# Query loads, share loads and projections moved in an eight-layer fusion kernel on one core

## What was changed

`project_heads` reads the tokens in place (the gap column behind each sequence is cleared instead) and its loops are written out. `qbd` is cleared and its first two fills are sent while the projections run. The eight share DMAs and the first four expert weight DMAs are issued on the sync queue inside the layernorm "m_ln". In "f2" the centre tap, with the residual folded in as `pos_w[1] + 1`, is an activation on ScalarE; VectorE keeps the two side taps.

```diff
-def layernorm(nc, core, tag, pieces, gaps=None, units=range(4)):
+def layernorm(nc, core, tag, pieces, gaps=None, units=range(4), fetch=None):
         with nc.Block() as block:
+            if fetch is not None:
+                block.sync(fetch)
...
-def project_heads(nc, core, tag, conv, q_all, k_all, v_all):
+def project_heads(nc, core, tag, conv, q_all, k_all, v_all, cleared, qbd, send_queries):
...
+        source = padded
         if conv:
-            xc = sb("xc", [P, BATCH, SEQ])
-            source = xc[:]
-        else:
-            source = padded
+            source = sb("xc", [P, BATCH, PADSEQ])
         with nc.Block() as block:
+            @block.sync
+            def _(sp):
+                sp.wait_ge(cleared, 2)
+                for n in range(2):
+                    sp.wait_ge(q_sb, pair0 + n + 1)
+                    send_queries(sp, n)
+
             @block.gpsimd
             def _(pool):
-                for s in S2:
-                    pool.memset(xs[s][:], 0.0).then_inc(x_made, 1)
...
-                        pool.tensor_copy(xs[s][:, :, 0:SEQ], source[:, ds(2 * n, 2), 0:SEQ]).then_inc(x_made, 1)
+                if conv:
+                    pool.memset(source[:, :, SEQ:], 0.0).then_inc(middle_made, 1)
+                for s in range(2):
+                    pool.memset(qbd[s][:], 0.0).then_inc(cleared, 1)
 
             @block.tensor
             def _(pe):
-                with pe.Fori(0, PAIRS // SLOTS) as i:
...
-                        x = xs[s][:, :, 0:SEQ]
+                if conv:
+                    pe.wait_ge(middle_made, 2)
+                for n in range(PAIRS):
+                    s = n % 2
+                    if conv and s == 0:
+                        pe.wait_ge(conv_step, n + 2)
...
+                    x = source[:, 2 * n:2 * n + 2, 0:SEQ]
...
             @block.scalar
             def _(act):
+                def centre_tap(i):
+                    batches = slice(4 * i, 4 * i + 4)
+                    act.activation(source[:, batches, 0:SEQ], padded[:, batches, 0:SEQ], ACT.Identity,
+                                   scale=middle[:, 0:1], bias=W[tag + "_pos_b"][:, 0:1]).then_inc(conv_act, 1)
+
+                if conv:
+                    act.wait_ge(middle_made, 2)
+                    centre_tap(0)
+                    centre_tap(1)
...
+                for n in range(PAIRS):
+                    if conv and n % 2 == 0 and n // 2 + 2 < PAIRS // 2:
+                        centre_tap(n // 2 + 2)
+                    act.wait_ge(qk_made, pair0 + n + 1)
...
             @block.vector
             def _(ve):
-                    ve.tensor_scalar(xc[:, batches, :], x, cw[:, 1:2], W[tag + "_pos_b"][:, 0:1], ALU.mult, ALU.add).then_inc(conv_step, 1)
...
-                    ve.tensor_tensor(xc[:, batches, :], xc[:, batches, :], x, ALU.add).then_inc(conv_step, 1)
...
+                def side_taps(i):
...
                 if conv:
+                    ve.tensor_scalar(middle[:], W[tag + "_pos_w"][:, 1:2], 1.0, None, ALU.add).then_inc(middle_made, 1)
+                    side_taps(0)
+                    side_taps(1)
+                for n in range(PAIRS):
+                    if conv and n % 2 == 0 and 2 <= n and n // 2 + 1 < PAIRS // 2:
+                        side_taps(n // 2 + 1)
...
 def dense_attention(nc, core, tag):
...
             @block.sync
             def _(sp):
-                sp.wait_ge(cleared, 2)
-                for two in range(BATCH // 2):
-                    if two >= 2:
-                        sp.wait_ge(s_made, 2 * G * (two - 1))
...
+                for two in range(2, BATCH // 2):
+                    sp.wait_ge(s_made, 2 * G * (two - 1))
+                    send_queries(sp, two)
 
             @block.gpsimd
             def _(pool):
-                for s in range(2):
-                    pool.memset(qbd[s][:], 0.0).then_inc(cleared, 1)
...
 def sparse_attention(nc, core, tag):
...
-                for b in range(BATCH):
-                    if b >= 2:
-                        sp.wait_ge(s_made, G * (b - 1))
...
+                for b in range(2, BATCH):
+                    sp.wait_ge(s_made, G * (b - 1))
+                    send_queries(sp, b)
...
-                for e in range(EXPERTS):
-                    if e >= 2:
-                        sp.wait_ge(down_made, CHUNKS * (e - 1))
...
+                for e in range(2, EXPERTS):
+                    sp.wait_ge(down_made, CHUNKS * (e - 1))
+                    fetch_expert(sp, e)
...
-                    if c == 0:
-                        ve.wait_ge(core.share_in, 16 * (e + 1))
+                    if m == 0:
+                        ve.wait_ge(core.share_in, 16 * EXPERTS)
...
-        with nc.sbuf_tensor("m_share", [P, 8, 1024], F32) as share:
-            with nc.Block() as block:
-                @block.sync
-                def _(sp):
-                    for e in range(8):
-                        sp.dma_start(share[:, e], core.share_dram[e].partition_broadcast(P)).then_inc(core.share_in, 16)
...
+            def fetch(sp):
+                for e in range(2):
+                    fetch_expert(sp, e)
+                for e in range(8):
+                    sp.dma_start(share[:, e], core.share_dram[e].partition_broadcast(P)).then_inc(core.share_in, 16)
+
+            layernorm(nc, core, "m_ln", lambda n: flat_out(n) if n < 4 else rolled_out(n), gaps=rolled[:, 8:, SEQ:], fetch=fetch)
...
-        layernorm(nc, core, "f2_ln", padded_out)
+        layernorm(nc, core, "f2_ln", padded_out, gaps=padded[:, :, SEQ:])
```

More of the change, by code:

```diff
@@ L413, in project_heads @@
     PAIRS = BATCH // 2
-    S2 = range(SLOTS)
     with ExitStack() as ctx:
@@ L418, in project_heads @@
         padded = core.normed[:, 0:BATCH * PADSEQ].rearrange("p (b n) -> p b n", n=PADSEQ)
-        xs = [sb(f"xs{s}", [P, 2, PADSEQ]) for s in S2]
         bqs = sb("bqs", [P, 1])
[L421 to L424, removed]
+        middle = sb("middle", [P, 1])
+        q_ps = [ps(f"q{s}", [P, 512]) for s in range(2)]
+        k_ps = [ps(f"k{s}", [P, 512]) for s in range(2)]
+        v_ps = [ps(f"v{s}", [P, 2, 2, P]) for s in range(2)]
+        bqs_made, middle_made, conv_step, conv_act, qk_made, v_made, q_sb, k_sb, v_sb = core.project_sems
         pair0 = PAIRS * core.projections
@@ new lines, in _ @@
+                if conv:
[4 more added lines that the diff above has]
+                        pe.wait_ge(conv_step, n + 2)
+                    if n >= 2:
+                        pe.wait_ge(q_sb, pair0 + n - 1)
+                        pe.wait_ge(k_sb, pair0 + n - 1)
+                    x = source[:, 2 * n:2 * n + 2, 0:SEQ]
+                    two = lambda t: t[:, 0:N].rearrange("p (b n) -> p b n", n=SEQ)
+                    pe.matmul(two(q_ps[s]), W[tag + "_wq"][:], x, start=True, stop=True)
+                    pe.matmul(two(k_ps[s]), W[tag + "_wk"][:], x, start=True, stop=True).then_inc(qk_made, 1)
+                    if n >= 2:
+                        pe.wait_ge(v_sb, pair0 + n - 1)
+                    for c in range(2):
+                        for f in range(2):
+                            mm = pe.matmul(v_ps[s][0:HALF, c, f], source[:, 2 * n + c, f * HALF:(f + 1) * HALF], W[tag + "_wv"][:],
+                                           start=True, stop=True)
+                    mm.then_inc(v_made, 1)
@@ L470, in _ @@
                 act.activation(bqs[:], W[tag + "_bq"][:], ACT.Copy, scale=SCALE).then_inc(bqs_made, 1)
                 act.wait_ge(bqs_made, one0 + 1)
[L472 to L476, removed]
+                for n in range(PAIRS):
+                    if conv and n % 2 == 0 and n // 2 + 2 < PAIRS // 2:
+                        centre_tap(n // 2 + 2)
+                    act.wait_ge(qk_made, pair0 + n + 1)
+                    act.activation(q_all[:, n * N:(n + 1) * N], q_ps[n % 2][:, 0:N], ACT.Identity, bias=bqs[:, 0:1], scale=SCALE).then_inc(q_sb, 1)
@@ L478, in _ @@
             @block.vector
             def _(ve):
[L480 to L483, removed]
+                def side_taps(i):
                     cw = W[tag + "_pos_w"]
-                    first, batches = ve.snap(4 * i), ds(ve.snap(2 * SLOTS * i), 2 * SLOTS)
-                    x = padded[:, batches, 0:SEQ]
-                    ve.tensor_scalar(xc[:, batches, :], x, cw[:, 1:2], W[tag + "_pos_b"][:, 0:1], ALU.mult, ALU.add).then_inc(conv_step, 1)
[L489 to L495, removed]
-                    ve.tensor_tensor(xc[:, batches, :], xc[:, batches, :], x, ALU.add).then_inc(conv_step, 1)
@@ L498, in leave_products @@
[L498 to L504, removed]
@@ L506, in _ @@
-                if conv:
[L507 to L516, removed]
+                    batches = slice(4 * i, 4 * i + 4)
@@ new lines, in side_taps @@
+                    ve.wait_ge(conv_act, i + 1)
+                    ve.scalar_tensor_tensor(source[:, batches, 1:SEQ], padded[:, batches, 0:SEQ - 1], cw[:, 0:1],
```

(79 more changed lines are left out.)

## The program it belongs to

```python
h = h + dense_attn(layernorm(h))            # "a0": 8 heads of 16, q = x Wq + bq, k = x Wk + bk, v = k
h = h + experts(layernorm(h))               # "m":  8 experts, gelu(x @ w1[e]) @ w2[e], weighted by router shares
h = h + window_mixing(layernorm(h))         # "a1": computed together with the experts
h = h + trig_ffn(layernorm(h))              # "f1"
h = h + decay_retrieval(layernorm(h))       # "a2"
h = h + sparse_attn(layernorm(h))           # "f2"
h = h + wide_attn(layernorm(h))             # "a3"
h = h + gated_expert(layernorm(h))          # "f3"

def sparse_attn(x):
    pos = conv1d(x, pos_w, taps=3, padding=1, per_channel=True)   # along the 141 tokens
    x = x + pos + pos_b
    q, k, v = split(x @ qkv_w.T + qkv_b)                          # 8 heads of 16
    idx = top_k(q k^T * scale, 16); attn = softmax over those 16; return (attn v) @ wo_w.T + wo_b
```

## The kernel as it stood

| | before |
|---|---|
| median of 3 runs (lowest, highest) | 2233.33 us (2232.2, 2236.32) |
| profiled execution: time, span | 2237.93 us, 2236.2 us |
| PE, DVE, ACT busy, share of the span | 73%, 72%, 61% |
| mean granted TensorE clock | 0.891 of full |
| "a0" projections: block begins, last v copy ends | 94.9 us, 129.6 us |
| "a0": clearing of the other buffers on GpSimd (5 `prob`, 2 `vs`) | 2.03 us and 0.99 us |
| "f2" projections: block begins, last v copy ends | 1398.6 us, 1443.8 us |
| "f2": clearing of the other buffers on GpSimd (4 `prob`, 2 `vs`) | 1.64 us and 0.99 us |
| last update of `h` in "a0" ends | 328.9 us |

### Profiler output for the unedited kernel

How to read it: one execution, slowest core, us unless ns; L and a number is a source line. 1 busy time by engine, 2 the same in 40 slices (tenths; PEclk the granted TensorE clock), 3 DMA queues, 4 the chain that set the end, 5 groups by cost and what they waited for, 6 DMA issues and landing times. The chain is left out here.

```text
span 2236.2 us, 43671 instructions
## 1 busy us (share of the span) xinstructions
PE 1638.7 (73%) x14668; PEld 1125.0 (50%) x14668; DVE 1607.0 (72%) x4097; ACT 1358.2 (61%) x3357; POOL 676.3 (30%) x1047
## 2 busy tenths in 40 slices
PE   3679987997645555655567698576666699999985
PEld 1478873444522222222234464465555478888853
DVE  5546656997679888988846554799999546656644
ACT  1247764453059999999971202189999556666640
POOL 2145544443130000000013221266666323333322
PEclk8789998997579999999997756889999889999995
DMA  5000011000000000000000000000000000000001
GB/s 149 1 11 15 15 37 65 29 29 1 1 6 1 1 1 1 1 1 1 1 1 0 0 0 0 2 11 10 9 10 10 1 1 1 1 1 1 1 1 42
DMA packets 28992, 26.40 MB, mean 12 GB/s; under 512 B 11170, under 2 KB 23120, under 8 KB 28672
## 3 DMA queue, kind: packets, MB, share of 16 engines
q1 hardware_dynamic: 27360, 22.26, 3.4%
q0 software_dynamic: 864, 1.43, 0.2%
q10 hardware_dynamic: 576, 0.26, 0.0%
HBM read 16.96 MB, written 2.34 MB: 9 GB/s over the span
## 5 line engine op out<-in xcount | busy, mean ns | idle before, releaser
L1408 PE MATMUL f_sum_ps<-f_value,f_cols 128*32 128x282 f32 x4096 | 271.0, 406 | 232.3 <-ACT f_value L1424 214.9
L1408 PEld LDWEIGHTS f_sum_ps<-f_value,f_cols 128*32 128x32 f32 x4096 | 121.6, 110 | 381.7 <-ACT f_value L1424 266.6
L1424 ACT ACTIVATE f_value<-f_sin_at 128x4512 f32<-128x4512 int16 x64 | 252.7, 3948 | 8.5 <-DVE f_sin_at L1463 8.5
L1424 ACT ACTIVATE f_value<-f_cos_at 128x4512 f32<-128x4512 int16 x64 | 252.6, 3948 | 0.0
L1455 DVE TENSOR_SCALAR f_angle<-normed,f_scale,f_shift 128x2256 int16<-128x2256 f32 x128 | 180.1, 1449 | 0.0
L787 PE MATMUL f_s_ps<-f_k_all,f_qbd 128*128 128x141 f32 x576 | 97.3, 308 | 96.9 <-ACT f_prob L864 87.4
L1896 POOL TENSOR_TENSOR a_prob<-a_prob,a_rinv 128x384 f32<-128x384 f32 x96 | 79.5, 828 | 247.8 <-DVE a_rinv L2065 247.8
L1371 POOL TENSOR_TENSOR h<-h,normed 128x1128 f32<-128x1128 f32 x2 | 5.1, 2570 | 490.4 <-ACT normed L1428 490.4
L2018 ACT ACTIVATE a_prob<-a_s_ps,a_negmax 128x141 f32<-128x141 f32 x288 | 105.3, 375 | 76.0 <-DVE a_negmax L2053 73.8
L787 PEld LDWEIGHTS f_s_ps<-f_k_all,f_qbd 128*128 128x128 f32 x576 | 78.0, 197 | 119.5 <-ACT f_prob L864 70.6
L1463 DVE TENSOR_SCALAR f_sin_at<-f_angle 128x4512 int16<-128x4512 int16 x64 | 85.4, 1335 | 42.9 <-ACT f_value L1424 42.6
(11 more groups left out here) (363 smaller groups left out, 4499.1 us busy)
## 6 DMA issues: line engine op xcount, KB each, us to landing
m_share<-expert_share SPq DMA_DIRECT2D x8, 512.0 KB, 7.6
m_w<-in_m_w SPq DMA_DIRECT2D x16, 256.0 KB, 2.8
f_qbd<-f_q_all SPq DMA_DIRECT2D x256, 8.8 KB, 1.8
a_qbd<-a_q_all SPq DMA_DIRECT2D x128, 17.6 KB, 1.9
out_h<-h SPq DMA_DIRECT2D x4, 564.0 KB, 4.3
tok_x<-in_x SPq DMA_DIRECT2D x4, 512.0 KB, 12.9
h<-in_txt POOLq DMA_DIRECT2D x1, 1232.0 KB, 12.3
w_f_we<-in_f_we SPq DMA_DIRECT2D x1, 1024.0 KB
```

Of the source, the lines that this page charges most:

```text
L1408: mm = pe.matmul(sum_ps[j % 2][q][32 * p:32 * (p + 1), 0:N], cols[:, j, r, cs], value[a % 3][:, i, t0:t0 + N], start=(r == 0 and cs == 1), ...
L1424: act.activation(value[a % 3][:], at[k % 2][:], ACT.Sin, bias=-math.pi, scale=STEP).then_inc(value_made, 1)
```

## A guess before measuring

The prediction took idle time at block edges, and VectorE in "f2"'s rounds, to bound the span: 7.4 + 1.5 + 4.5 + 8.7 + 1.3 + 5.6 = 29 us, so 2233.3 becomes 2204 us, range 2197 to 2212.

## On the chip

New time over old: 0.9849, so faster.

The changed kernel takes 2199.97 us (median of 4 runs, 2198.91 to 2200.91) against 2232.76 us before (4 runs, 2229.54 to 2236.32): 32.8 us less, a ratio of 0.9849 with a 95% interval of 0.9833 to 0.9865. The forecast was 2204 us.

The account below looks back on a forecast made before the run.

Parts of the forecast that it names:

- First score behind the projections: Edge from projections to scores: only clearing of the other buffers stays ahead; 7.4 us gained in "a0", 5.6 us in "f2".
- First projection of "a0" without GpSimd's copy: Start of "a0" projections: no wait for GpSimd's clearing and copy, start near 95.0 instead of 96.51 us, 1.5 us gained.
- The projections behind it: Projections of "a0": bound by TensorE at 1.83 us a pair, and staying so.
- Layernorm ahead of the experts: Before the experts: the block requesting the shares goes, so the first layernorm matmul starts some 4.5 us sooner than at 333.79.
- the early weights bring nothing: Expert weights requested early: gain nothing, since no matmul waited for them and the transfers already overlapped the layernorm.
- Rounds of "f2": Projections of "f2": 5.2 us a round falls to VectorE's about 3.75 us, TensorE 3.66; six rounds give back 8.7 us.
- The start: Projections of "f2": the first projection starts 1.3 us sooner.
- The way in which the kernel could have ended slower: Both projections: TensorE's clock stays at half, some 28 pairs lose 1.7 us each, 48 us, about 2252 us; slower 0.02.
- what is saved at a block's edge simply reaches the end: Whole kernel: idle time at block edges counts in full, nothing in the score loops changes, so savings should reach the end.

## Review

### Why the prediction was right, and what it left out

The kernel became 32.8 us faster (2232.76 to 2199.97 us), and the main cause is idle time taken off the edges between blocks, together with a convolution that no longer binds VectorE: in the profiled executions the stretches that the change touches became 30.1 us shorter. In the two attentions ("a0" dense, "f2" sparse) the clearing of the query buffers and the first query DMAs moved into the projections: the first score starts 3.29 us behind the last v copy instead of 10.85, and 2.91 instead of 8.70, 13.3 us together. With only that put back, the two gaps were 10.85 and 8.69 us again and the kernel took 2219.58 us. The separate block for the share requests cost 4.6 us. In "f2" a projection round fell from 5.20 to 3.65 us.

Term by term, forecast and measured (both traces):

- First score behind the projections: forecast 7.4 us gained in "a0" and 5.6 in "f2", measured 7.56 and 5.79. The clearing of the other buffers is what remained, as foreseen.
- First projection of "a0" without GpSimd's copy: forecast 1.5 us, measured 1.58. With the copies alone put back the start moved by 1.1 us; where the other 0.5 us came from is not shown, as the written-out loops were never undone alone. The projections behind it were said to stay at their pace; they gained 0.93 us, most of it in the second pair, which took 2.00 us at a granted clock of 0.91 instead of 2.81 us at 0.65.
- Layernorm ahead of the experts: forecast 4.5 us sooner, measured 4.59. With the requests put back in their own block and the early weights back with the experts the edge grew by 4.56 us, and the layernorm by 1.7 us more, at a granted clock of 0.72 instead of 1.00 in its first 10 us; the forecast had no term for that. The 1.7 us are not all the block's: the same layernorm was 1.0 us longer when the changed kernel itself was run again. That the early weights bring nothing agrees with the experts' stage, which did not get shorter (161.86 us before, 163.25 after, 162.40 with requests and weights put back). These three lengths go with the clock granted in the stage's first 20 us (0.77, 0.71, 0.74), so the early requests need not be what made it longer.
- Rounds of "f2": forecast 3.75 us bound by VectorE, 8.7 us gained; measured 3.65 us, and 8.45 us for the projections. Two misses cancel in that: the six rounds behind the first gained 9.2 us, and the first lost 0.8 (6.19 us at a granted clock of 0.59, before 5.38 us at 0.69). It was also not VectorE that bound the new rounds but TensorE, busy for all of the 21.91 us of these six, against VectorE's 21.50; 3.65 us is twice the 1.83 us of a pair in "a0", where VectorE was busy for 19.16 of 32.17 us only. The start came 1.20 us sooner, forecast 1.3. The reason for the shorter round is above all the centre tap and the residual addition, not the absent copies or loops: with those two steps alone back on VectorE a round took 4.97 us, with the copies alone back it stayed at 3.65. The Trainium skill, Perfetto Trace Analysis, section Optimizing Scalar/DVE Operations, says that when VectorE is saturated it can pay to give some work to ScalarE; this trace agrees, ScalarE taking 0.84 us for what cost VectorE 0.56 and 0.75.

The way in which the kernel could have ended slower, a TensorE at half clock through both projections, did not come: the granted clock was 0.94 and 0.92 there (0.91 and 0.96 before).

The terms sum to 29.0 us by forecast and to 30.1 us by the traces. The step that failed is the sentence that what is saved at a block's edge simply reaches the end: it took every untouched stage to be as long as before. They were not. Beside the touched 30.1 us the two profiled spans differ by another 8.9 us (39.0 in all); as that execution of the kernel before was 5.2 us over its median, some 2.7 us of this are left at the medians. That the time stayed in the range in spite of it is in part luck, since in four variants of the changed kernel, each with one part put back, the total grew by 3 to 9 us more than the stretches of that part. The largest piece, 3.4 us, is the wide attention, which the change does not touch: in its first 20 us TensorE was granted 0.59 of its clock before and 0.81 after, both mixes of the two levels 1.2 and 2.4 GHz, and the stage took 373.5 and 370.1 us. In all eight profiled executions the length goes with that clock: 370.0 to 370.3 us at 0.80 or 0.81 (the changed kernel twice, and the variant with the queries put back), 372.4 us at 0.73, 373.5 to 374.3 us at 0.59 to 0.62 (the kernel before and three variants). In the 20 us behind, the clock was 1.00 in both kernels, with TensorE busy for 18.93 and 19.10 us; ahead of the stage, in the last 9.3 us of the layernorm of the changed kernel, TensorE was busy for 3.74 us and granted 0.50. The Trainium skill, TensorE: Matmul & The Clock Gate, section Part 1, holds that the throttled state is the default and activity releases it; these rows agree.

The executions of the kernel before point the same way for the whole. In six of them the mean granted clock was 0.899, and they took 2229.54 to 2230.56 us; five at 0.891 or 0.892 took 2236.24 to 2238.32 us, and the four at 0.895 to 0.897 lay between. Against the changed kernel's 2199.97 us (0.898 to 0.903) the first six are 29.6 to 30.6 us longer, about what the touched stretches give.

This is also why undoing parts one at a time does not add up in the totals. Queries put back cost 19.6 us (2219.58 less 2199.97), the two convolution steps 11.2, the shares 8.8, the copies 10.9: 50.5 us for a change worth 32.8. By their own stretches they are worth 13.3, 8.0, 4.6 (6.3 with the slower layernorm) and 2.0 us, 27.9 us together, close to the 30.1.

What stays open is why an execution meets the favourable clock in the wide attention. The changed kernel met it in both profiled executions, the variant with the queries put back did, and the other three did not, with one profiled execution each. The total of the changed kernel repeated (2199.97 and 2199.77 us), that of the kernel before, spread over 8.8 us, did not. A pause of about 4.3 us ahead of the first layernorm, in which GpSimd alone cleared a buffer once more, does not settle it: the median rose by 5.9 us and the fifteen stages behind the pause kept their lengths to 0.15 us; only then did lengths change, above all those of the wide attention and of the layernorm behind it, by 2.3 and 1.1 us. Even the stage ahead of the first layernorm, which no edit touches, took 45.0 to 46.2 us in the eight profiled executions.

### What to carry to other kernels

Where stages end with all engines meeting, read each edge by itself: the time from the last useful instruction to the next one is paid in full, and clearing, first loads and requests that need nothing from the stage before belong inside that stage, beside its work. Inside a stage, take work from the engine that fills the round until another one fills it (here VectorE at 5.20 us, then TensorE at 3.65 with VectorE close behind), and no further. Judge an edit of a few microseconds by the stretch that it touches: the total also carries clock differences of untouched stages, up to 4 us in one stage here.

### What the runs showed of the hardware

- The same stage with the same instructions took 370.0 to 374.3 us, and the clock granted in its first 20 us told which: 0.80 or 0.81 with 370.0 to 370.3 us, 0.73 with 372.4, 0.59 to 0.62 with 373.5 to 374.3.
- One and the same program took different times: the kernel before took 2229.54 to 2230.56 us at a mean granted clock of 0.899 and 2236.24 to 2238.32 us at 0.891 or 0.892. The changed kernel stayed between 2198.91 and 2201.27 us in two separate sets of four runs.
- With every engine meeting in between, the next stage's first matmul followed VectorE's last instruction by 0.33 us (end of the first layernorm to the first projection).
